# A four-layer graph network: TensorE's query fetch in the HGT layer, moved one group ahead

### What is the reference?

```python
kt = einsum('nhi,thij->tnhj', k, relation_att)[edge_type, src]
e = (q[dst] * kt).sum(-1) * relation_pri[edge_type] * scale
m = segment_max(e, dst)
ex = exp(e - m[dst])
denom = segment_sum(ex, dst)
a = ex / denom[dst]
vt = einsum('nhi,thij->tnhj', v, relation_msg)[edge_type, src]
agg = segment_sum(a[..., None] * vt, dst)
out = relu(_decomp(agg, node_type, w_comp_a, w_basis_a) + node_feat @ loop_weight + bias)
```

### What was edited?

TensorE's fetch becomes a function. Group 0 is fetched ahead of the loop, and at the place of group q TensorE fetches group q + 1. The waits inside the fetch are those of before, for the group that it fetches: its one-hots have landed, and the product two groups earlier has been read out of the bank. The other engines' programs are unchanged.

```diff
         @block.tensor
         def _(pe):
+            def fetch(q):
+                windows = group_windows(nc, c, pe, q)
+                pe.wait_ge(f.hot_t_moved[q % ROW_RING], 16 * (q // ROW_RING + 1))
+                if q >= 2:
+                    pe.wait_ge(product_ready, q - 1)
+                for u in range(GROUP):
+                    for part in range(3):
+                        last = nc.tensor.matmul(in_bank(query_banks[q % 2], u, D), in_bank(f.onehot_t[:, q % ROW_RING], u, P),
+                                                parts[part][:, windows[u], :], start=part == 0, stop=part == 2)
+                last.then_inc(f.fetched, 1)
+
+            fetch(0)
             for k in range(N_CHUNKS + 1):
                 for kind, q in order(k):
                     if kind == 0:
-                        windows = group_windows(nc, c, pe, q)
-                        pe.wait_ge(f.hot_t_moved[q % ROW_RING], 16 * (q // ROW_RING + 1))
-                        if q >= 2:
-                            pe.wait_ge(product_ready, q - 1)
-                        for u in range(GROUP):
-                            for part in range(3):
-                                last = nc.tensor.matmul(in_bank(query_banks[q % 2], u, D), in_bank(f.onehot_t[:, q % ROW_RING], u, P),
-                                                        parts[part][:, windows[u], :], start=part == 0, stop=part == 2)
-                        last.then_inc(f.fetched, 1)
+                        if q + 1 < groups_all:
+                            fetch(q + 1)
                     else:
                         pe.wait_ge(f.hot_moved[q % HOT_RING], 16 * (q // HOT_RING + 1))
                         chunked_sum_tensor(nc, c, f, pe, q)
```

### Where does the old version spend its time?

How to read it: one execution, slowest core, us unless ns; L and a number is a source line. 1 busy time by engine, 2 the same in 40 slices (tenths; PEclk the granted TensorE clock), 3 DMA queues, 4 the chain that set the end, 5 groups by cost and what they waited for, 6 DMA issues and landing times. The chain is left out here.

```text
span 3711.5 us, 60713 instructions
## 1 busy us (share of the span) xinstructions
PE 2308.8 (62%) x17813; PEld 2019.6 (54%) x17814; DVE 2138.3 (58%) x5167; ACT 312.5 (8%) x738; POOL 1653.9 (45%) x1674
## 2 busy tenths in 40 slices
PE   3499999949999441845771524645279325555554
PEld 2399999939999431734661413534224225454442
DVE  5588888884333640845787023645685335556666
ACT  0111111110000110000000100000003111001001
POOL 0177777700000027777720577777000577564410
PEclk9699999965555655555555556757689556566567
DMA  1366666603222142745630435545105545454430
GB/s 30 100 192 186 185 185 186 185 23 91 76 76 59 46 114 64 192 121 137 169 120 4 114 81 136 159 115 143 33 3 221 197 131 176 124 168 124 123 121 21
DMA packets 268484, 439.14 MB, mean 118 GB/s; under 512 B 50325, under 2 KB 156547, under 8 KB 264611
## 3 DMA queue, kind: packets, MB, share of 16 engines
q1 hardware_dynamic: 201762, 271.75, 23.1%
q0 software_dynamic: 66560, 165.39, 17.8%
HBM read 329.19 MB, written 107.76 MB: 118 GB/s over the span
## 5 line engine op out<-in xcount | busy, mean ns | idle before, releaser
L985 POOL DMA_INDIRECT rows<-gat_table,idx_src x832 | 814.3, 979 | 515.8 <-POOLq L1666 262.9
L695 POOL DMA_INDIRECT rows<-rel_src_table,idx x416 | 435.8, 1048 | 297.6 <-DVE idx L1303 152.7
L935 DVE TENSOR_TENSOR acc<-acc,psum 128x136 f32 (+1 forms) x1248 | 370.0, 296 | 170.3 <-DVE acc L935 53.3
L913 PE MATMUL psum<-rows,wide_a 128*128 128x136 f32 x1664 | 361.4, 383 | 50.9 <-issue 25.6
L1131 POOL DMA_INDIRECT x_nodes<-typed_table,idx_typed x212 | 201.3, 949 | 393.0 <-DMA h_t_spill<-h_t 310.9
L913 PEld LDWEIGHTS psum<-rows,wide_a 128*128 128x128 f32 x1664 | 313.6, 273 | 62.8 <-issue 35.5
L913 PE MATMUL psum<-values,wide_a 128*128 128x144 f32 x832 | 203.0, 410 | 195.2 <-issue 128.5
L671 PE MATMUL psum<-weighted,onehot 128*128 128x128 f32 x832 | 322.1, 491 | 0.2 <-issue 0.2
L913 PEld LDWEIGHTS psum<-values,wide_a 128*128 128x128 f32 x832 | 170.2, 279 | 219.8 <-issue 216.1
L1086 PE MATMUL psum<-dst_parts,onehot_t 128*128 x2496 | 256.2, 178 | 50.1 <-DVE onehot_t L707 21.3
L808 PE MATMUL psum<-ident,h_nodes 128*104 128x128 f32 (+3 forms) x80 | 20.4, 424 | 416.1 <-DVE h_nodes L1062 396.7
(11 more groups left out here) (380 smaller groups left out, 4290.2 us busy)
## 6 DMA issues: line engine op xcount, KB each, us to landing
wide_a<-hot_rows SPq DMA_DIRECT2D x208, 256.0 KB
stash<-values SPq DMA_DIRECT2D x104, 256.0 KB
values<-stash SPq DMA_DIRECT2D x104, 256.0 KB, 2.6
hot_rows<-wide_a SPq DMA_DIRECT2D x104, 256.0 KB
onehot_t<-hot_t_rows SPq DMA_DIRECT2D x208, 128.0 KB, 3.0
typed_table<-ring SPq DMA_DIRECT2D x25, 1024.0 KB, 3.9
edge_row<-dst_rows SPq DMA_DIRECT2D x106, 128.0 KB
edge_row<-relation_rows SPq DMA_DIRECT2D x106, 128.0 KB
```

The costliest lines, as they stand in the source:

```text
L695: nc.gpsimd.indirect_dma_start(out=rows[:, g, u, :], out_offset=None, in_=table[:, :], in_offset=bass.IndirectOffsetOnAxis(ap=idx[:, g * G ...
L913: last = nc.tensor.matmul(f.stages[n % len(f.stages)][:, (u % 2) * f.width:(u % 2 + 1) * f.width], f.onehot[:, q % HOT_RING, u, :], f.valu ...
L935: nc.vector.tensor_tensor(c.acc[:, windows[u], :], c.acc[:, windows[u], :], f.stages[n % len(f.stages)][:, (u % 2) * f.width:(u % 2 + 1) * ...
L985: nc.gpsimd.indirect_dma_start(out=rows[:, q % GAT_RING, u, 0:GAT_ROW], out_offset=None, in_=table[:, :], in_offset=bass.IndirectOffsetOnA ...
```

### How long did it take before?

| what | value |
|---|---|
| time, median of 3 runs | 3712.93 us (3712.61 to 3714.41) |
| the profiled execution | 3713.3 us |
| its span in the profile | 3711.5 us |
| TensorE matmuls busy | 2308.8 us (62%) |
| VectorE busy | 2138.3 us (58%) |
| GpSimd busy | 1653.9 us (45%) |
| ScalarE busy | 312.5 us (8%) |
| mean granted TensorE clock | 0.677 of full speed |
| query fetches (L1212), first and last start | 2906.5 and 3581.7 us |

### Faster or slower?

The edit saved 3.1% of the run time.

| | before | after |
|---|---|---|
| time, median | 3713.67 us (3712.61 to 3715.56, 4 runs) | 3597.11 us (3595.25 to 3598.88, 4 runs) |
| ratio | | 0.9686, 95% interval 0.9669 to 0.9702 |
| span of the profiled execution | 3711.5 us | 3595.1 us |
| VectorE waits for the query fetch | 142.2 us, 76 times | 0.4 us, twice |
| VectorE's products wait for gathered rows | 103.0 us | 133.9 us |

A forecast was written before the change was run, and what follows sets the result against it. No engine was taken as full; a loop through VectorE and TensorE set the time, with GpSimd's gathers the other limit. 142.2 - 23 - 25 = 94 us less, 3713 - 94 = 3619 us; expected 3620 us, between 3598 and 3662 us.

The forecast's parts named there:

- The loop through two engines: Product and sum pairs of neighbouring chunks: VectorE weighs, TensorE sums, then fetches, VectorE waits; 142.2 us of waits, 76 times.
- What stays of the wait: VectorE's wait for the query fetch: pairs cost perhaps 4.0 us, so about 0.3 us of each of 76 waits stays, 23 us.
- The gathers: GpSimd's row gathers, 5.0 us a group: in the first chunk with sums beside it, 25 us of saving become row waits.
- The sum: Whole kernel: 142.2 us of fetch waits less 23 and 25 us gives 94 us saved, 3713 to 3619 us.
- The way to the other side: Sums wait behind the fetch, traffic delays gathers and one-hot loads: 78 pairs lengthen, about 3730 us; slower by over 0.2%: 0.03.

### Why was the prediction right in its direction and mechanism, and wrong in its size?

The change makes the kernel 116.6 us faster, from 3713.67 to 3597.11 us. The HGT layer takes its groups of edges in five chunks, and from the second chunk on, query fetches and products of one chunk alternate with the weighing and summing of the chunk before. The main cause: VectorE no longer waits for queries that TensorE fetched only after the sums of another group. This wait was 142.2 us before and 0.4 us after; 30.9 us of it came back as waits for gathered rows. The prediction gave 94 us, and the measured time lies 0.9 us under the low end of its range, 3598 us.

**The loop through two engines** (weigh, sum, fetch, multiply, each waiting for the last): right. In the old order a pair of product and sum took 5.0 to 5.7 us with no engine full. In the new one it takes 3.54 us where rows are in time, and that is VectorE's own work, with 0.21 us between its two additions as the only gap. The prediction had read 3.6 us for it. With the new order kept but each fetch held until the product just before it was done, the kernel took 3599.26 us: nearly all of the gain comes from the fetch's place ahead of the sums.

**What stays of the wait, 0.3 us for each of 76 times, 23 us:** this is the term that was mis-sized; 0.4 us stayed in all. The prediction took TensorE's part as 2.05 us of sums and 1.58 us of fetch, raised it to 4.0 us for handovers, and so made TensorE the longer part. Both numbers came from the old loop. The 2.05 us of sums was read in a stretch with a granted clock of 0.50, the lower of its two levels, 1.2 GHz; in the new order the four sums take 1.2 us at 2.4 GHz, and the pair right behind the one that was read, in the kernel before, already had sums of 1.25 us at a clock of 0.84. And the handovers belonged to the old loop, in which each engine started only when the other had ended. In the new order what an engine needs is ready ahead of time, except for the weighing before a sum. With six unread matmuls put behind each fetch, which lengthen TensorE's part by 1.3 us, the kernel took 3600.82 us, at most 3.7 us more (on the chip of that run the old kernel too took 1.7 us more than 3713.67 us); TensorE's part then was 3.57 us without a gap, so at the full clock its own part is 2.3 us and its slack 1.2 us. Even 3.63 us, the prediction's parts at the low clock without the added handovers, would have stood only 0.1 us over VectorE's 3.54 us.

**The gathers, 25 us turned into waits for rows in the first chunk with sums:** about right, at 30.9 us. 21.3 us of waits fell in that chunk (the 25 us were worked out from no row, so that coming this near is in part luck) and 9.0 us in the next one, where the prediction had none. With one gather for each group in place of four, the same change was worth 154.6 us (3638.34 to 3483.79 us) and no longer 116.6 us. Chunk by chunk the cut freed 22.6 and 9.9 us in those two and nothing in the last two, where 18 and 10 groups are gathered beside 24 and 18 that are summed.

**The sum:** 142.2 - 23 - 25 = 94 us was predicted. With the measured terms it is 142.2 - 0.4 - 30.9 = 110.9 us; 3.6 us more came from a wait in front of one product that the trace calls issue and that went too. About 2 us of the 116.4 us between the spans are not accounted for.

**The way to the other side** (sums held up behind a fetch placed ahead of them, transfers slowed down, about 3730 us): it did not come. TensorE moved the same work, and the sums start 0.1 us after the weighing as before. The traffic did get denser, 186 in place of 144 GB/s in the third chunk, while a gather still went out each 1.25 us.

**Is it the clock?** TensorE's granted clock rose in those four chunks, from between 0.61 and 0.64 to between 0.73 and 0.86, so part of the gain could have been its doing. It is not the main cause. With unread matmuls (their result is used by nobody) in TensorE's idle time of the old order the clock rose to 0.88 to 0.91, above the new kernel's, and the time fell by 27.4 us only, to 3687.11 us: the wait for the fetch was still 113.5 us. With such matmuls in the new order the clock rose as well, and the time stayed at 3597.61 us. The Trainium skill, page "TensorE: Matmul & The Clock Gate", section "What's actually happening", says that the clock's gate follows how busy TensorE has been. The traces agree in part: in the second chunk of the new kernel the clock is 1.00 where pairs follow in 3.5 us and falls to 0.55 where they begin to wait for rows and follow in 5.0 us, but at the same 5.0 us it is back at 0.84 by 3160 us, so the pace of the pairs alone does not tell the clock. The windows of the new kernel in the second and fourth chunk (stretch, its length, busy time of PE, PEld, DVE, ACT and POOL with instructions, clock, DMA share, GB/s):

```profile
3080.00:3100.00 20.00, 14.46 (x105) 11.33 (x104) 14.91 (x35) 2.30 (x4) 15.42 (x16) 1.00 0.69 205
3100.00:3120.00 20.00, 13.82 (x80) 12.43 (x80) 12.57 (x29) 2.64 (x5) 15.12 (x17) 0.55 0.60 182
...
3160.00:3170.00 10.00, 6.04 (x41) 5.10 (x40) 6.14 (x15) 1.18 (x3) 7.56 (x9) 0.84 0.62 183
```

```profile
3340.00:3355.00 15.00, 11.21 (x78) 8.79 (x76) 12.41 (x32) 1.85 (x3) 11.57 (x12) 1.00 0.74 224
```

At 3100 us VectorE has used up the six groups that GpSimd had gathered ahead during the softmax; the product rate drops to the gathers', and the clock falls after it. There a slow TensorE costs nothing, as the rows are later than it.

**The low clock in the new order.** The trace of the new kernel has one pair, in the third chunk, with the clock at 0.50 and the rows in time:

```profile
3215.28:3218.82 3.54, 2.92 (x19) 2.69 (x18) 3.01 (x9) 0.62 (x1) 2.70 (x3) 0.50 0.69 208
```

```profile
3215.28 0.68 DVE L1162 TENSOR_TENSOR wide_a<-h_t,psum 128x512 f32<-128x512 f32 x1
...
3217.38 2.26 PE L913 MATMUL psum<-values,wide_a 128*128 128x144 f32 x8 [0.62 <-issue]
...
3218.82 0.68 DVE L1162 TENSOR_TENSOR wide_a<-h_t,psum 128x512 f32<-128x512 f32 x1
...
3219.43 1.49 PE L1210 MATMUL psum<-dst_part,onehot_t 128*128 x12
```

The sums take 3219.43 - 3217.38 = 2.05 us, as in the old kernel at this clock, and still the pair takes 3.54 us and the next one 3.59 us, at 0.61. So TensorE just fits beside VectorE at the low clock too. The 0.4 us of the old wait that stayed are 0.2 us in each of two first pairs after a softmax, which take 3.82 us at a clock of 0.50.

**What stays open:** this is one pair inside the alternation. No run held the clock at its lower level over many pairs with the rows in time. Open too is a single run of the old kernel at 3553.87 us, of which there is no trace.

### What carries over to other kernels?

When two engines hand one piece of work back and forth, look for the step that does not depend on the last hand-over and put it ahead of the one that does. Here the same instructions in another order took 3.54 us for a pair instead of 5.0 to 5.7 us, and the position counted, not the depth: with a stricter wait that leaves the fetch only the time of reduction and weighing, the kernel took 3599.26 us, so that at most 2.2 of the 116.6 us were lost. Estimate the new loop from each engine's work laid end to end. Durations and handovers read inside the old loop, where both engines idle and TensorE runs at its low clock, make the other engine look like a limit that it is not. And ask what feeds the loop at the new pace: 31 us went to gathers that had been just fast enough.

### What did the runs show of the hardware that was not expected?

- The fetch's twelve matmuls of 128 bf16 columns take the same time at both clocks: 1.58 and 1.60 us in the first chunk of the kernel before, at a clock of 0.50, and 1.52 to 1.62 us in the new kernel at 1.00 (the profile models the ends of matmuls). From start to start the four float32 sums fell from 2.05 to 1.22 us. A higher clock shortened only one of TensorE's two parts.

```profile
2953.77 1.58 PE L1212 MATMUL psum<-dst_part,onehot_t 128*128 x12 [3.48 <-DVE wide_a L1162]
2958.80 1.60 PE L1212 MATMUL psum<-dst_part,onehot_t 128*128 x12 [3.45 <-DVE wide_a L1162]
```

- A gather's row in the profile is not its transfer. In the new kernel's trace the last gather of the group that the product at 3139.39 us needs starts at 3136.62 us; its row ends at 3137.57, and the product is released 1.8 us later. The Trainium skill, page "Perfetto Trace Analysis", section "DMA Instruction — SWDGE (GPSIMD)", says that such a row ends when the descriptors have been generated, not when the data has moved; these 1.8 us agree with it.
- Unread matmuls are nearly free and a way to find slack: in the new order 1.3 us more of them behind each fetch cost at most 3.7 us over the whole kernel, so TensorE's idle time there was real.
